# Attention's small matrix M through C = G Wv and two-head Y products, in place of G times a prepared B

**Trace summary.** One profiled execution on the slowest core, in us unless ns is written; L12 is line 12 of the kernel. 1 busy time (PEld: TensorE's weight loads), 2 busy tenths in 40 slices (PEclk: granted clock), 3 DMA queues, 4 the chain that ended last, 5 costly groups with the idle time before them and its releaser, 6 DMA issues.

```text
span 409.0 us, 9190 instructions
## 1 busy us (share of the span) xinstructions
PE 393.0 (96%) x2818; PEld 364.1 (89%) x2818; DVE 355.8 (87%) x969; ACT 242.2 (59%) x569; POOL 115.3 (28%) x271
## 2 busy tenths in 40 slices
PE   4999999999999999999999999999999999999856
PEld 3888899999999999999999999999999999999745
DVE  6477898989898889998988998989888999898996
ACT  4656665666556656665565566655655666556342
POOL 4034122333332223333322233333222333331100
PEclk9999999999999999999999999999999999999998
DMA  8940000000000000000000000000000000000000
GB/s 222 315 136 0 2 2 14 15 13 13 13 13 13 5 8 13 13 13 13 13 13 12 1 13 13 13 13 13 13 13 0 13 13 13 13 13 14 14 15 26
DMA packets 11358, 11.19 MB, mean 27 GB/s; under 512 B 761, under 2 KB 10962, under 8 KB 11346
## 3 DMA queue, kind: packets, MB, share of 16 engines
q1 hardware_dynamic: 11346, 11.04, 9.0%
HBM read 6.84 MB, written 4.19 MB: 27 GB/s over the span
## 4 chain that ended last, share of the span: by engine, by line
PE 89%; DVE 5%; POOL 1%; DMA 1%; ACT 1%; issue 1%; SPq 0%; POOLq 0%
PE ps_m L842 27%; PE ps_h L892 9%; PE ps_gb L828 7%; PE ps_gb L831 7%; PE ps_gb L827 7%; PE ps_h L884 5%; PE ps_x L777 3%; PE ps_m L811 3%; PE ps_up L875 2%; PE ps_up L872 2%; PE ps_gate L872 2%; PE ps_up L871 2%; PE ps_gate L875 2%; PE ps_gate L871 2%; PE ps_x L852 2%; PE ps_x L775 2%
## 5 line engine op out<-in xcount | busy, mean ns | idle before, releaser
L370 ACT COPY GB<-ps_gb 128x512 f32<-128x512 f32 x128 | 75.1, 587 | 102.1 <-PE ps_gb L831 101.7
L842 PE MATMUL ps_m<-GB,A_T 128*128 128x128 f32 x1024 | 135.3, 276 | 0.1
L842 PEld LDWEIGHTS ps_m<-GB,A_T 128*128 128x128 f32 x1024 | 127.5, 191 | 7.0 <-ACT GB L370 5.4
L295 POOL TENSOR_TENSOR var<-mv,eps 128x2 f32<-128x2 f32 x64 | 28.0, 438 | 262.5 <-DVE mv L462 262.5
L827 PE MATMUL ps_gb<-B_hi,G_hi 128*128 128x512 f32 x128 | 61.0, 477 | 0.0
L831 PE MATMUL ps_gb<-B_hi,G_lo 128*128 128x512 f32 x128 | 50.9, 398 | 0.0
L828 PE MATMUL ps_gb<-B_lo,G_hi 128*128 128x512 f32 x128 | 50.9, 397 | 0.0
L892 PE MATMUL ps_h<-wd_T,hz_T 128*128 128x128 f32 x372 | 48.1, 280 | 1.2 <-ACT hz_T L388 1.2
L892 PEld LDWEIGHTS ps_h<-wd_T,hz_T 128*128 128x128 f32 x372 | 45.2, 196 | 1.7 <-ACT hz_T L388 1.7
L298 POOL TENSOR_TENSOR rstd<-var,half 128x2 f32<-128x2 f32 x64 | 44.6, 697 | 5.0
L544 DVE TENSOR_TENSOR h<-ps_up,silu 128x352 f32<-128x352 f32 x62 | 32.5, 524 | 15.0 <-ACT silu L404 14.3
(11 more groups left out here) (149 smaller groups left out, 765.6 us busy)
## 6 DMA issues: line engine op xcount, KB each, us to landing
out_dram<-x_all SPq DMA_DIRECT2D x31, 128.0 KB, 1.7
x_all<-in_L_attn_x_dram SPq DMA_DIRECT2D x1, 3840.0 KB, 16.4
wq_in<-in_L_attn_Wq_dram SPq DMA_DIRECT2D x1, 512.0 KB, 3.7
wk_in<-in_L_attn_Wk_dram SPq DMA_DIRECT2D x1, 512.0 KB, 4.7
wv_in<-in_L_attn_Wv_dram SPq DMA_DIRECT2D x1, 512.0 KB, 6.9
wo_in<-in_L_attn_Wo_dram SPq DMA_DIRECT2D x2, 256.0 KB, 7.7
x_all<-in_L_attn_x_dram SPq DMA_DIRECT2D x2, 128.0 KB, 5.8
ffn_in<-in_L_ffn_w_down_dram SPq DMA_DIRECT2D x1, 176.0 KB, 6.8
```

The costliest lines, as they stand in the source:

```text
L370: nc.scalar.copy(GB[:, c, :], ps_gb[c % 2][:, :]).then_inc(s_gbs, 1)
L842: mm = nc.tensor.matmul(ps_m[:, M_], A_T[:, 4 * c + k, :], GB[:, c, k * D:(k + 1) * D], start=first, stop=last)
```

**Starting point.**

| | before |
|---|---|
| device time, median of 3 runs (lowest to highest) | 413.38 us (412.51 to 413.64) |
| span of the profiled execution, first to last instruction | 409.0 us |
| granted TensorE clock, mean | 0.996 of full speed |
| busy: TensorE matmul / weight load | 96% / 89% of the span |
| busy: VectorE / ScalarE / GpSimd | 87% / 59% / 28% |
| chain of work that ended last, share of TensorE / VectorE | 89% / 5% |

**Reference program.**

```python
q = (x @ Wq + bq).reshape(b, l, N_HEAD, HEAD_DIM)     # x: (32, 256, 128), 16 heads of 64
k = (x @ Wk + bk).reshape(b, l, N_HEAD, HEAD_DIM)
v = (x @ Wv + bv).reshape(b, l, N_HEAD, HEAD_DIM)
scores = jnp.einsum('blhd,bmhd->bhlm', q, k) * scale
attn = jnp.einsum('bhlm,bmhd->blhd', scores, v)
out = attn.reshape(b, l, N_HEAD * HEAD_DIM) @ Wo + bo
...
x = x + _L0_attn_ref(_layernorm(x, axis=-1), Wq, bq, Wk, bk, Wv, bv, Wo, bo)
x = x + _L0_ffn_ref(_layernorm(x, axis=-1), w_gate, w_up, w_down)   # inputs and weights rounded to fp4 in blocks of 16
```

**Modification.** B is gone. Wv is centred as it was loaded: GpSimd subtracts its last row, and VectorE splits it into two fp32r parts. Per sequence, TensorE forms C = G Wv (two groups of 512 columns, three fp32r products each), and ScalarE copies it out. Then come 16 fp32 products Y, each with the 64 columns of C of one head as weights and A of that head as moving data. Even heads write partitions 0 to 63 of a bank and odd heads 64 to 127. ScalarE copies Y out, and eight fp32 products with Wo sum M.

```diff
+            pool.wait_ge(s_win[2], 16)
+            pool.wait_ge(s_wvlast, 16)
+            nc.gpsimd.tensor_tensor(wv_c[0:P - 1, :], wqkv_in[2][0:P - 1, :], wv_last[0:P - 1, :],
+                                    ALU.subtract).then_inc(s_wvc, 1)
...
+            nc.vector.tensor_copy(wv_hi[:, :], wv_c[:, :]).then_inc(s_wvhi, 1)
+            dve.wait_ge(s_wvhi, 1)
+            nc.vector.tensor_tensor(wv_lo[:, :], wv_c[:, :], wv_hi[:, :].bitcast(F32), ALU.subtract).then_inc(s_wvlo, 1)
...
             def step(i, s):                       # ScalarE
...
                 if have(i):
-                    gb_copy(i, 0)
+                    c_copy(i, 0)
                 if have(U):
                     xz_high_part(U)
+                if have(i):
+                    c_copy(i, 1)
                 if have(V):
                     h_square(V)
-                if have(i):
-                    gb_copy(i, 1)
...
-                if have(i):
-                    gb_copy(i, 2)
...
                 if have(i):
-                    gb_copy(i, 3)
+                    y_copy(i, 0)
+                    y_copy(i, 1)
...
-            for g in range(NC):
-                head_products(g, b_banks[g], wkv_T[1], wo_in)
...
-                nc.tensor.matmul(ps_gb[c % 2][:, :], G_hi[:, :], B_hi[:, cols], start=True, stop=False)
-                nc.tensor.matmul(ps_gb[c % 2][:, :], G_hi[:, :], B_lo[:, cols], start=False, stop=False)
+                nc.tensor.matmul(ps_cy[c][:, :], G_hi[:, :], wv_hi[:, cols], start=True, stop=False)
+                nc.tensor.matmul(ps_cy[c][:, :], G_hi[:, :], wv_lo[:, cols], start=False, stop=False)
...
-                nc.tensor.matmul(ps_gb[c % 2][:, :], G_lo[:, :], B_hi[:, cols], start=False,
-                                 stop=True).then_inc(s_gbp, 1)
+                nc.tensor.matmul(ps_cy[c][:, :], G_lo[:, :], wv_hi[:, cols], start=False,
+                                 stop=True).then_inc(s_cp, 1)
+
+            def y_product(i, c):
+
+                if isinstance(i, int) and i == 0:
+                    pe.wait_ge(s_as, 2 * (c + 1))
+                after(pe, s_cs, i, 2, c + 1)
+                for k in range(4):
+                    for r in range(2):
+                        j = 2 * (4 * c + k) + r
+                        last = nc.tensor.matmul(ps_cy[c][r * HEAD_DIM:(r + 1) * HEAD_DIM, k * P:(k + 1) * P],
+                                                C_sb[:, j * HEAD_DIM:(j + 1) * HEAD_DIM], A_T[:, j, :], start=True,
+                                                stop=True)
+                last.then_inc(s_yp, 1)
 
             def m_sum(i, c):
...
-                after(pe, s_gbs, i, NC, c + 1)
+                after(pe, s_ys, i, 2, c + 1)
                 for k in range(4):
-                    first, last = c == 0 and k == 0, c == NC - 1 and k == 3
-                    mm = nc.tensor.matmul(ps_m[:, M_], A_T[:, 4 * c + k, :], GB[:, c, k * D:(k + 1) * D], start=first,
-                                          stop=last)
-                if last:
+                    j = 4 * c + k
+                    mm = nc.tensor.matmul(ps_m[:, M_], Y_sb[:, j, :], wo_in[:, j, :], start=(j == 0),
+                                          stop=(j == NP - 1))
+                if c == 1:
                     mm.then_inc(s_mp, 1)
...
             def step(i, s):                       # TensorE
                 X, U, V = i - 1, i - 2, i - 3
                 if have(i):
-                    gb(i, 0)
+                    c_product(i, 0)
                 if have(U):
                     z_transposes(U)
                 if have(i):
-                    gb(i, 1)
+                    c_product(i, 1)
...
-                if have(i):
-                    m_sum(i, 0)
-                    gb(i, 2)
                 if have(U):
                     gate_up(U, 0)
                 if have(i):
-                    m_sum(i, 1)
-                    gb(i, 3)
+                    y_product(i, 0)
+                    y_product(i, 1)
                 if have(U):
                     gate_up(U, 1)
-                if have(i):
-                    m_sum(i, 2)
                 if have(V):
                     h_transposes(V)
                 if have(i):
-                    m_sum(i, 3)
+                    m_sum(i, 0)
                 if have(i + 1):
                     gram(i + 1, 1 - s)
                 if have(i):
+                    m_sum(i, 1)
                     attn_out(i, s)
```

More of the change, by code:

```diff
@@ L83, in preln_block @@
         wqkv_in = [sb(f"w{n}_in", [P, HD]) for n in "qkv"]
-        bias_in = sb("bias_in", [3 * NP, P])
-        bias_T = sb("bias_T", [P, 3 * NP])
+        bias_in = sb("bias_in", [2 * NP, P])
+        bias_T = sb("bias_T", [P, 2 * NP])
         minus_last = sb("minus_last", [P, HN])
-        w_last = sb("w_last", [P, 3, NP])
-        wkv_T = [sb(f"w{n}_T", [P, NP, P]) for n in "kv"]
+        w_last = sb("w_last", [P, 2, NP])
+        wk_T = sb("wk_T", [P, NP, P])
         wq_T = sb("wq_T", [P, H, P])
-        wo_in = sb("wo_in", [P, H, D])
+        wo_in = sb("wo_in", [P, NP, D])
         A_T = sb("A_T", [P, H, P])
-        B_hi = sb("B_hi", [P, H * D], F32R)
-        B_lo = sb("B_lo", [P, H * D], F32R)
+        wv_last = sb("wv_last", [P, HD])
+        wv_c = sb("wv_c", [P, HD])
+        wv_hi = sb("wv_hi", [P, HD], F32R)
+        wv_lo = sb("wv_lo", [P, HD], F32R)
         bo_row = sb("bo_row", [P, D])
@@ L122, in preln_block @@
         G_lo = sb("G_lo", [P, D], F32R)
-        GB = sb("GB", [P, NC, 512])
+        C_sb = sb("C_sb", [P, HD])
+        Y_sb = sb("Y_sb", [P, NP, P])
         M_sb = sb("M_sb", [P, D])
@@ L147, in preln_block @@
         hz_T = sb("hz_T", [P, T, 3 * P])
-        ps_gb = [ps("ps_gb0"), ps("ps_gb1")]
+        ps_cy = [ps("ps_cy0"), ps("ps_cy1")]
         ps_x = ps("ps_x")
@@ L156, in preln_block @@
         X_T, GRAM = slice(0, XW), slice(XW, XW + D)
-        b_banks = ps_gb + ps_h
         M_, O_ = slice(0, D), slice(D, D + XW)
         s_win = [sem(f"w{n}_loaded") for n in "qkvo"]
+        s_wvlast, s_bv = sem("wv_last_loaded"), sem("bv_loaded")
+        s_wvc, s_wvhi, s_wvlo = sem("wv_centred"), sem("wv_hi_ready"), sem("wv_lo_ready")
         s_wffn, s_bias = sem("ffn_weights_loaded"), sem("biases_loaded")
@@ L166, in preln_block @@
         s_wtp, s_wlast, s_wtc = sem("wT_psum"), sem("w_last_copied"), sem("wT_centred")
-        s_wpad, s_qbias = sem("head_blocks_zeroed"), sem("wT_bias_copied")
-        s_abp, s_as, s_bhi, s_blo = sem("AB_psum"), sem("A_copied"), sem("B_hi_copied"), sem("B_lo_copied")
+        s_qbias = sem("wT_bias_copied")
+        s_abp, s_as = sem("A_psum"), sem("A_copied")
         s_fq, s_fsq, s_fz, s_ftp, s_fts = (sem("ffn_quant_step"), sem("ffn_sq_ready"), sem("ffn_z_ready"),
@@ L175, in preln_block @@
         s_gram, s_ghi, s_glo, s_xaT = sem("gram_psum"), sem("G_hi_ready"), sem("G_lo_ready"), sem("xa_T_ready")
-        s_gbp, s_gbs, s_mp, s_ms = sem("GB_psum"), sem("GB_ready"), sem("M_psum"), sem("M_ready")
+        s_cp, s_cs, s_yp, s_ys = sem("C_psum"), sem("C_ready"), sem("Y_psum"), sem("Y_ready")
+        s_mp, s_ms = sem("M_psum"), sem("M_ready")
         s_o, s_x1 = sem("O_psum"), sem("x1_ready")
@@ L187, in w_banks @@
         def w_banks(n):
-            return ps_h if n == 1 else ps_gb
+            return ps_h if n == 1 else ps_cy
         def after(eng, s, n, per=1, k=None):
@@ L212, in preln_block @@
         END = NB - 1
-        gu_banks = [(ps_gate, ps_up), (ps_gb[0], ps_gb[1])]
+        gu_banks = [(ps_gate, ps_up), (ps_cy[0], ps_cy[1])]
         def banks(b, t):
@@ L235, in _ @@
                     sp.dma_start(seq(0), x_v[:, 0, :]).then_inc(s_x0, 16)
-                    for k, b in enumerate((bq, bk, bv)):
+                    for k, b in enumerate((bq, bk)):
                         sp.dma_start(bias_in[k * NP:(k + 1) * NP, :],
                                      b.rearrange("(c p) -> c p", p=P)).then_inc(s_bias, 16)
[L240 to L244, removed]
+            sp.dma_start(wv_last[0:P - 1, :], Wv[P - 1:P, :].to_broadcast([P - 1, HD])).then_inc(s_wvlast, 16)
+            sp.dma_start(wv_c[P - 1:P, :], bv.rearrange("(a d) -> a d", a=1)).then_inc(s_bv, 16)
+            sp.dma_start(wo_in[:, :, :], Wo.rearrange("(c p) n -> p c n", p=P)).then_inc(s_win[3], 16)
             sp.dma_start(seq(1), x_v[:, 1, :]).then_inc(s_x1in, 16)
@@ L273, in _ @@
         def _(pool):
-            for r in range(2):
-                nc.gpsimd.memset(wo_in[(1 - r) * HEAD_DIM:(2 - r) * HEAD_DIM, r:H:2, :], 0.0).then_inc(s_wpad, 1)
-                pool.wait_ge(s_wpad, r + 1)
             nc.gpsimd.memset(ident[:, :], 0.0).then_inc(s_eye0, 1)
@@ L328, in centre_wq_half @@
                 act.wait_ge(s_biasp, 1)
-                nc.scalar.copy(bias_T[:, :], ps_x[:, 0:3 * NP]).then_inc(s_bT, 1)
+                nc.scalar.copy(bias_T[:, :], ps_x[:, 0:2 * NP]).then_inc(s_bT, 1)
                 act.wait_ge(s_wtp, 2)
```

(67 more changed lines are left out.)

**After the run.** Change in run time: +7.7%.

The changed kernel takes 444.81 us (median of 4 runs, 443.13 to 446.01) against 413.51 us (4 runs, 412.51 to 414.10). The ratio is 1.0768, with a 95% interval of 1.073 to 1.0805: it is slower by about 31 us. The prediction was 387 us.

What follows compares the result with a forecast made beforehand. TensorE was taken to bound the steady steps at 11.65 us; a step of about 10.85 us saves 0.8 x 32 = 26 us, the preparation perhaps 1 us more, from 413.51 to 387 us, range 376 to 404.

Steps and rivals of the forecast that it cites:

- the halves overlap: Y products on TensorE: one on the left half runs beside the next on the right, 8 x 0.22 = 1.8 us.
- strongest way to the other side: Halves do not overlap: each Y product costs 0.22 us, the step needs 6.8 instead of 6.4 us, about 425 us; slower 0.18.
- TensorE's sum: Per step, C 1.4, sum with Wo 1.8, Y 1.8: 5.0 us instead of 6.4, TensorE falls to about 10.25 us.
- waits and switches: VectorE's waits, C's copies and switches between whole and half array keep part of the gain from arriving; step about 10.85 us.
- the next limit: VectorE, estimated at about 10.5 us of work a step, not far below TensorE's 11.65 us.
- a step of 10.85 us: Steady step after the change, from 11.65 us: 0.8 x 32 = 26 us saved.
- ScalarE's Y copies ahead of the second silu: Copying both Y groups just before the second silu can lengthen VectorE's silu wait, 7.1 us in 18 waits before.
- the copies of C: ScalarE's copies of C stand before the gate product and are among the costs that keep the step at about 10.85 us.
- the preparation: Before the steps: B products and copies go, a first C, Y, M chain with two copies is longer; together perhaps 1 us less.

**Why the prediction was wrong: the overlap came, a load and a loop took more than it gave.**

**The main cause.** The changed kernel is 31 us slower for two reasons in the main, and neither is the new product itself. First, a load of 127 rows (Wv's last row, written to 127 partitions) runs on a single one of the 16 DMA engines and holds the first C product back from about 16 us to 34.84 us. With 128 rows in that load, and no other change, the kernel took 428.0 us in place of 444.8. Second, the new order of instructions on ScalarE and TensorE closes a loop of waits (second C product, its copy, the square of h, VectorE's passes, the gate bank, and on to the next C) of 12.09 us a step, longer than the 11.65 us of TensorE's work that bounded the step before. With the square of h put ahead of the second copy of C, the two halves of the sum with Wo (M) put together, and the 128 rows, the step is 11.00 us and the kernel takes 395.45 us, faster than the 413.25 us of the kernel before in the same batch.

**Right: the halves overlap.** The forecast was that two Y products on the two halves of the array run side by side, 16 of them in about 1.8 us in place of 3.6. The trace has them in 1.97 us. The Trainium skill, TensorEngine Tiling (Array Packing), section Key Properties, says that different tiles can load weights and multiply in parallel; the trace agrees, with those 1.97 us and with matmul records that start in pairs, 6 to 7 ns apart. So the forecast's strongest way to the other side, halves that do not overlap, is not how it got there.

**Right: TensorE's sum, nearly.** The forecast took 1.4 us off TensorE's step of 11.65 us, to 10.25 us, and then guessed 10.85 us with waits and switches. With both orders repaired the step is 11.00 us, and the chain stays on TensorE. VectorE, which the forecast had as the next limit at about 10.5 us a step, was busy 226.07 of 240 us there, 10.36 us a step. TensorE's rows of that kernel show where 0.75 us went (start us, us, engine, line, operation):

```profile
205.10 0.40 PE L815 MATMUL ps_cy<-wv_hi,G_lo 128*128 128x512 f32 x1
205.61 0.40 PE L870 MATMUL ps_gate<-wg_hi,xz_hi 128*128 128x352 f32 x1
...
206.83 1.97 PE L826 MATMUL ps_cy<-A_T,C_sb 128*64 128x128 f32 x32
208.73 0.43 PE L870 MATMUL ps_gate<-wg_hi,xz_hi 128*128 128x352 f32 x1
```

The last C product, 0.24 us of work, is done at 205.34 and the first gate product starts at 205.61: 0.27 us, in which ScalarE ends its copy of the quantised rows (at 205.47). The first gate group takes 1.22 us from start to start where six products of 0.16 us need 0.96. The 1.90 us from Y's start to the next product are 0.12 over the forecast's 1.78, and the second gate group adds 0.1.

**Wrong: the step that the change as written would have.** This is the step that failed: the forecast took a step of 10.85 us, 26 us saved over 32 steps, and the steady steps took 12.09 us, 11.9 us lost over 27. It priced each wait on its own, as fractions of a microsecond, and did not follow one instruction through the new order. It named ScalarE's Y copies ahead of the second silu (the activation of the gate product) as the risk, but VectorE's wait for silu came to only 3.4 us in the whole execution. It also named the copies of C, as a small cost ahead of the gate product; but the second of them, moved ahead of the square of h, lay on a loop. That square feeds two passes on VectorE, which stand ahead of the product h; h frees the gate bank; and TensorE now has the second gate product, and behind it the sum, the product with M, the down product and the next C, waiting on that bank. So the copy's delay lies in every step. Putting the square back ahead, alone, took the step from 12.09 to 11.64 us. A second piece was opened by the split of M: its last half stands right in front of the product with M, so M's 0.3 us copy and the way there and back, 0.57 us, lie bare. Putting the halves together, alone, took the step to 11.45 us. Both together: 11.00 us. The steps are the larger part of the 58 us between forecast and result: 27 steps at 12.09 in place of 10.85 are 33 us, of which the two orders make 29 (12.09 in place of 11.00).

**Wrong: the preparation.** The forecast had it 1 us shorter, by the products and copies of B that go. It put nothing down for the new load of 508 KB. Wv's own load of 512 KB lands in 6 to 7 us; this one took 27.0 us, and the first C started 16.0 us later than the first G product before. Filling the 127 rows from 127 different rows of another matrix left it at 26.6 us, so it is not the repeated read; 128 rows landed in 7.8 us. From 9 to 16 us, while it ran, 0.06 of the DMA engines' time was busy at 26 GB/s, one engine of 16. The Trainium skill, DMA: Bandwidth & Descriptors, section Why a DMA increments its semaphore by 16 and not by 1, states the rule: a transfer is split over the largest number of engines up to 16 that divides the slowest dimension of both sides, and 127 partitions go to one. The trace agrees, with 0.06 of the engines busy for 127 rows and 1.01 over the same stretch with 128. TensorE also stood idle from about 16 to 34.8 us; its granted clock was 0.50 from 26 to 31 us, the lower of its two levels (1.2 GHz in place of 2.4), and the first Y group took 3.57 us in place of 1.97.

**Not settled.** The first gate product's 0.27 us wait and its slower group stayed in all runs and were not tried alone. What the switch between whole and half array costs was not measured by itself; the rows around Y leave about 0.3 us for it (0.09 before, 0.12 within, 0.10 behind). The first four steps took 5.3 us longer than before. Putting both orders back, with 127 rows (of another matrix) in the load, took 3.5 of these off (41.73 us); with the 128 rows as well they took 45.36 us against 39.94 before, since TensorE then waits 5.33 us behind the landing of x. No run tried to mend that.

**What to carry to other kernels.**

When a change cuts the work of the engine that bounds a step, follow one step round the new program order, engine by engine, and add up the loop: once the bounding engine has slack, an instruction moved by one place on a half-idle engine can set the step (ScalarE was busy 55% of the span, and one place cost 0.45 us a step). Of every new load, look at the number of rows as well as the bytes: with 127 rows the load used one DMA engine, and writing one row more, which nobody reads, brought the first C product 19 us forward and took 17 us off the time. And when a kernel gets slower, read what each part measured before dropping the idea: the saving of 0.65 us a step was there, behind the two orders that were put back.

**What the runs showed of the hardware that was not expected.**

- A load of 127 x 4 KB ran at 508 KB / 27.0 us = 19 GB/s on average, on one DMA engine by the busy share of 0.06, and three issues behind it on the same queue took 5.08, 6.95 and 10.69 us; with 128 rows it landed in 7.8 us, and the three issues took 0.29, 0.38 and 1.56 us.
- 16 fp32 products of 64 weight columns each, alternating between the two halves of the array, took 1.97 us, the time of about nine whole-array products of 0.22 us. Their matmul records start in pairs, 6 to 7 ns apart, one pair every 109 ns. Their weight loads took 140 ns each, where loads of 128 columns took 192.
- While TensorE stood idle, from about 16 to 34.8 us, its granted clock fell: 0.73 on average from 16 to 26 us, 0.50 from 26 to 31 us (1.2 GHz), and still 0.75 from 35 to 47 us, when it was at work again. With 128 rows it was 1.00 from 16 to 26 us, with TensorE busy 9.19 of 10 us, and still 1.00 from 26 to 31 us, with TensorE busy 1.15 of 5 us; it then fell to 0.57 from 31 to 35 us, when TensorE was at work again.
